# A decoder layer on eight cores: work of three engines re-dealt, five transfers in flight instead of three, new orders on every engine

**Profiler page.** The page is one execution under the profiler, slowest core; times in us unless marked ns, Lnnn a source line. Parts: engine busy times, 40 slices in busy tenths (PEclk is TensorE's granted clock), DMA queues, the critical chain, the costliest instruction groups (busy, mean ns, idle before and its releaser), DMA issues.

```text
span 196.7 us, 3832 instructions; the slowest of 8 cores (192.0 to 196.7 us)
## 1 busy us (share of the span) xinstructions
PE 178.9 (91%) x1088; PEld 148.7 (76%) x1088; DVE 155.8 (79%) x448; ACT 123.7 (63%) x360; POOL 94.4 (48%) x139
## 2 busy tenths in 40 slices
PE   5899889999999899999899989978988699999990
PEld 5564479798785578888788788967977589999970
DVE  0049656697999999999999999999998946775473
ACT  2346347696899989997998667677542423344330
POOL 2031057604465484687879457772751304513221
PEclk9999999999999999999999999999999969999997
DMA  5997999259900590630300000039500002000001
GB/s 134 251 230 217 265 285 301 118 155 274 318 3 2 165 347 26 199 122 3 107 0 0 5 2 0 0 67 358 167 5 0 0 9 101 2 2 0 3 0 53
DMA packets 6355, 21.12 MB, mean 107 GB/s; under 512 B 704, under 2 KB 1088, under 8 KB 6336
## 3 DMA queue, kind: packets, MB, share of 16 engines
q1 hardware_dynamic: 6336, 20.89, 34.5%
HBM read 20.62 MB, written 0.26 MB: 106 GB/s over the span
## 4 chain that ended last, share of the span: by engine, by line
PE 28%; DVE 22%; POOL 15%; DMA 15%; issue 14%; ACT 3%; POOLq 0%; SPq 0%; DVEq 0%; ACTq 0%
DMA raw<-in_q 6%; POOL head_rstd L1361 5%; PE region L561 5%; POOL probs L1373 4%; DMA raw<-in_qkv 3%; DMA raw<-in_ug 3%; PE region L683 3%; DVE head_stats L1640 3%; DVE catq L1727 2%; DMA raw<-in_kx 2%; PE turn L361 2%; DVE qn L1658 2%; PE p_last L639 2%; DVE fy L1588 2%; PE region L710 2%
## 5 line engine op out<-in xcount | busy, mean ns | idle before, releaser
L1088 ACT ACTIVATE probs<-cum,negmax 128x128 f32<-128x128 f32 x64 | 22.9, 385 | 10.4 <-DVE negmax L1688 10.3
L1373 POOL TENSOR_TENSOR probs<-probs,precip 128x512 f32<-128x512 f32 x16 | 19.2, 1204 | 16.0 <-DVE precip L1693 15.9
L1361 POOL TENSOR_TENSOR head_rstd<-head_rstd,half_neg 128x4 f32<-128x4 f32 x24 | 25.8, 1076 | 2.0
L1360 POOL TENSOR_SCALAR head_rstd<-head_stats 128x4 f32<-128x4 f32 x24 | 5.8, 244 | 30.0 <-DVE head_stats L1640 29.7
L561 PEld LDWEIGHTS region<-yt,raw 128*128 128x128 f32 x128 | 15.7, 192 | 4.0 <-DMA raw<-in_ug 3.0
L1397 POOL TENSOR_TENSOR part<-act,weight 128x128 f32<-128x128 f32 x16 | 7.5, 480 | 23.1 <-ACT act L1147 12.3
L561 PE MATMUL region<-yt,raw 128*128 128x128 f32 x128 | 16.3, 277 | 1.9 <-DMA raw<-in_ug 1.9
L1070 ACT ACTIVATE qn<-region,head_shift,head_rstd 128x128 f32<-128x128 f32 x40 | 15.6, 513 | 2.7 <-DVE head_shift L1648 2.2
L361 PE MATMUL turn<-ident,qn 128*128 128x128 f32 x96 | 14.5, 276 | 0.9 <-ACT qn L1070 0.6
L1088 ACT ACTIVATION_READ_ACCUMULATOR probs<-cum,negmax 128x1 f32 x64 | 14.3, 224 | 0.0
L361 PEld LDWEIGHTS turn<-ident,qn 128*128 128x128 f32 x96 | 11.1, 140 | 4.0 <-DVE qn L1658 1.3
(11 more groups left out here) (237 smaller groups left out, 537.3 us busy)
## 6 DMA issues: line engine op xcount, KB each, us to landing
raw<-in_q SPq DMA_DIRECT2D x8, 512.0 KB, 5.5
raw<-in_proj SPq DMA_DIRECT2D x8, 512.0 KB, 5.3
raw<-in_ug SPq DMA_DIRECT2D x4, 512.0 KB, 5.5
raw<-in_w SPq DMA_DIRECT2D x4, 512.0 KB, 4.3
raw<-in_vx SPq DMA_DIRECT2D x2, 512.0 KB, 5.0
raw<-in_kx SPq DMA_DIRECT2D x2, 512.0 KB, 5.9
raw<-in_out SPq DMA_DIRECT2D x2, 512.0 KB, 6.1
raw<-in_v SPq DMA_DIRECT2D x2, 512.0 KB, 6.3
```

The costliest lines, as they stand in the source:

```text
L1088: done = act.activation(probs[:, n % 2, h, :], p_score[:, h, :], ACT.Exp, bias=negmax[:, n % 2, h:h + 1], accum_out=psums[:, n % 2, h:h + 1])
L1361: pool.tensor_tensor(rstd, rstd, half_neg[:, 0:UNIT], ALU.pow).then_inc(rooted, 1)
L1373: pool.tensor_tensor(probs[:, n % 2], probs[:, n % 2], precip[:, n % 2, :].unsqueeze(2).to_broadcast([P, UNIT, P]), ALU.mult).then_inc(p_n ...
```

**Starting point.**

| | before |
|---|---|
| median of 3 runs | 199.12 us (198.59 to 208.61) |
| profiled execution | 198.49 us |
| span of the slowest core in it | 196.7 us |
| TensorE busy | 178.9 us (91%) |
| VectorE busy | 155.8 us (79%) |
| ScalarE busy | 123.7 us (63%) |
| GpSimd busy | 94.4 us (48%) |
| HBM read | 20.62 MB |

**Computes.**

```python
# x, ctx: (16, 128, 256) f32.  D = 256, 16 query heads, 8 key/value heads of 128
h = LN(x + mix(x))                    # rms, qkv, cumulative sums, y; u * silu(g) @ w_out.T
l = ln(h)                             # cross-attention block with fp8-rounded inputs
q, k, v, qx = [fp8(l / scale) @ w for w in (wq, wk, wv, wqx)]   # q, k, qx then normalised per head
kx, vx = split(ctx @ w_kv_x.T)        # kx normalised per head
core = softmax(q @ k.T * s) @ v ;  xout = softmax(qx @ kx.T * s) @ vx
cat = concatenate([core, xout])       # 32 heads of 128
h = LN(h + fp8(cat / smooth) @ wproj * scale)
out = LN(h + experts(h))              # 8 experts, top 2, rank 16 changes to W1 and W2
```

**Change tried.** The number of outstanding transfers goes from 3 to 5, with a new order of the transfers and new slots. ScalarE does `normalise` for seven units (7, 9, 10, 12, 13, 14, 15), as four activations with a scale, GpSimd for the other nine. VectorE adds all front sums and 14 of the 16 unit sums. VectorE makes 20 low halves instead of 27 and GpSimd 14 instead of 7; VectorE applies the statistics of 13 items instead of 9 and keeps one v block instead of four. `reciprocal` waits for the normalisation of two units before instead of one. The orders of all engines are new. Of them only GpSimd's and the tables of the attention are shown; the many lines of the others move calls.

```diff
-IN_FLIGHT = 3
+IN_FLIGHT = 5
...
-TRANSFERS = [("x", 0), ("qkv", 0), ("qkv", 1), ("vx", 0), ("ctx", 0), ("kx", 0), ("vec", 0), ("q", 1), ("q", 0), ("out", 0), ("ug", 0),
+TRANSFERS = [("x", 0), ("qkv", 0), ("qkv", 1), ("ctx", 0), ("vec", 0), ("kx", 0), ("vx", 0), ("q", 0), ("k", 0), ("ug", 1), ("ug", 0),
...
-    [("v", 0, 0), ("v", 0, 1), ("q", 6, 1), ("proj", 5, 0), ("proj", 4, 1), ("proj", 6, 1), ("proj", 6, 0)]}
+    ("proj", 4, 0)], "pool": [("q", 0, 0), ("q", 2, 0), ("k", 0, 1), ("k", 1, 0), ("v", 1, 0), ("q", 7, 1), ("proj", 5, 1), ("proj", 5,
+    0), ("proj", 2, 0), ("proj", 3, 1), ("proj", 6, 1), ("proj", 2, 1), ("proj", 3, 0), ("proj", 6, 0)]}
...
-APPLIED = {"dve": [("kx", 0, 0), ("k", 0, 0), ("q", 1, 0), ("q", 2, 0), ("k", 0, 1), ("k", 1, 1), ("q", 4, 1), ("q", 6, 0), ("kx", 1,
-    1)], "act": [("kx", 0, 1), ("q", 0, 0), ("k", 1, 0), ("q", 3, 0), ("kx", 1, 0), ("q", 0, 1), ("q", 1, 1), ("q", 2, 1), ("q", 4, 0),
-    ("q", 7, 0), ("q", 3, 1), ("q", 5, 0), ("q", 5, 1), ("q", 6, 1), ("q", 7, 1)]}
-KEPT_V = {"dve": [("vx", 1, 1), ("vx", 1, 0), ("v", 0, 1), ("v", 1, 1)], "act": [("vx", 0, 0), ("vx", 0, 1), ("v", 0, 0), ("v", 1, 0)]}
-CAT_SUMS = {"dve": [0, 2, 3, 4, 5, 6, 8, 9, 13, 14, 15], "pool": [1, 7, 10, 11, 12]}
-FRONT_SUMS = {"dve": [(0, 0), (1, 0), (1, 1)], "pool": [(0, 1)]}
+APPLIED = {"dve": [("kx", 0, 1), ("kx", 0, 0), ("k", 0, 0), ("q", 1, 0), ("q", 2, 0), ("k", 0, 1), ("q", 1, 1), ("k", 1, 1), ("q", 7,
+    0), ("q", 4, 1), ("q", 5, 1), ("q", 6, 0), ("kx", 1, 1)], "act": [("q", 0, 0), ("k", 1, 0), ("q", 3, 0), ("kx", 1, 0), ("q", 0, 1),
+    ("q", 2, 1), ("q", 4, 0), ("q", 3, 1), ("q", 5, 0), ("q", 6, 1), ("q", 7, 1)]}
+KEPT_V = {"dve": [("vx", 1, 0)], "act": [("vx", 0, 0), ("vx", 0, 1), ("vx", 1, 1), ("v", 0, 0), ("v", 0, 1), ("v", 1, 0), ("v", 1, 1)]}
+CAT_SUMS = {"dve": [0, 1, 2, 3, 4, 5, 8, 7, 9, 10, 11, 13, 14, 15], "pool": [6, 12]}
+NORMALISED = {"dve": [], "act": [7, 9, 10, 12, 13, 14, 15], "pool": [0, 1, 2, 3, 4, 5, 6, 8, 11]}
+FRONT_SUMS = {"dve": [(0, 0), (0, 1), (1, 0), (1, 1)], "pool": []}
...
+        def wait_normalised(eng, n):
+            for by, units in NORMALISED.items():
+                if n in units:
+                    eng.wait_ge(p_normed[by], units.index(n) + 1)
...
+                def normalise(act, n):
+                    act.wait_ge(recip_done, n + 1)
+                    for h in range(UNIT):
+                        done = act.activation(probs[:, n % 2, h, :], probs[:, n % 2, h, :], ACT.Copy, scale=precip[:, n % 2, h:h + 1])
+                    done.then_inc(p_normed["act"], 1)
...
                 def reciprocal(dve, n):
                     dve.wait_ge(exp_done, n + 1)
-                    wait(dve, p_normed, n - 1)
+                    if n >= 2:
+                        wait_normalised(dve, n - 2)
...
@@ gpsimd, the middle of the attention @@
                 normalise(pool, 6)
                 split_low(pool, ("proj", 5), 0)
-                head_root(pool, ("q", 4, 1))
-                normalise(pool, 7)
-                split_low(pool, ("proj", 4), 1)
+                split_low(pool, ("proj", 2), 0)
                 head_root(pool, ("q", 6, 0))
                 head_root(pool, ("q", 5, 1))
+                split_low(pool, ("proj", 3), 1)
+                split_low(pool, ("proj", 6), 1)
+                split_low(pool, ("proj", 2), 1)
                 normalise(pool, 8)
-                normalise(pool, 9)
+                split_low(pool, ("proj", 3), 0)
+                head_root(pool, ("q", 7, 1))
+                split_low(pool, ("proj", 6), 0)
                 head_root(pool, ("kx", 1, 1))
-                normalise(pool, 10)
                 head_root(pool, ("q", 6, 1))
+                cat_add(pool, 6)
```

More of the change, by code:

```diff
@@ L91 @@
-FRONT_SUMS = {"dve": [(0, 0), (1, 0), (1, 1)], "pool": [(0, 1)]}
-TURNS = [("x",), ("ctx",), ("y", 0), ("y", 1), ("in", 0), ("kx", 0, 1), ("kx", 0, 0), ("q", 0, 0), ("k", 0, 0), ("q", 1, 0), ("in", 1),
[3 rows of a table removed]
+TRANSFERS = [("x", 0), ("qkv", 0), ("qkv", 1), ("ctx", 0), ("vec", 0), ("kx", 0), ("vx", 0), ("q", 0), ("k", 0), ("ug", 1), ("ug", 0),
+    ("out", 0), ("q", 2), ("ug", 2), ("ug", 3), ("out", 1), ("q", 1), ("v", 0), ("q", 3), ("vx", 1), ("v", 1), ("k", 1), ("kx", 1),
+    ("q", 7), ("w1", 0), ("q", 4), ("w1", 1), ("q", 6), ("proj", 0), ("q", 5), ("a2", 0), ("proj", 4), ("proj", 2), ("proj", 5),
+    ("proj", 1), ("proj", 6), ("proj", 3), ("b1", 0), ("w2", 1), ("proj", 7), ("w2", 0), ("low", 0)]
@@ new lines @@
+SLOTS = [-1, 2, 1, -1, -1, 9, 11, 7, 0, 10, 2, 4, 8, 5, 12, 9, 6, 7, 3, 2, 1, 11, 0, 3, 5, 1, 4, 8, 6, 9, 10, 11, 12, 2, 1, 7, 8, 8, 9,
+    1, 7, 11]
+SPLIT = [("q", 0), ("k", 0), ("q", 2), ("q", 1), ("v", 0), ("q", 3), ("k", 1), ("v", 1), ("q", 4), ("q", 7), ("q", 5), ("proj", 5),
+    ("q", 6), ("proj", 6), ("proj", 2), ("proj", 3), ("proj", 4)]
+LOWS = {"dve": [("q", 0, 1), ("k", 0, 0), ("v", 0, 0), ("q", 2, 1), ("q", 1, 1), ("q", 1, 0), ("q", 3, 0), ("q", 3, 1), ("k", 1, 1),
+    ("v", 0, 1), ("v", 1, 1), ("q", 4, 0), ("q", 4, 1), ("q", 5, 1), ("q", 7, 0), ("q", 5, 0), ("q", 6, 1), ("q", 6, 0), ("proj", 4, 1),
+    ("proj", 4, 0)], "pool": [("q", 0, 0), ("q", 2, 0), ("k", 0, 1), ("k", 1, 0), ("v", 1, 0), ("q", 7, 1), ("proj", 5, 1), ("proj", 5,
+    0), ("proj", 2, 0), ("proj", 3, 1), ("proj", 6, 1), ("proj", 2, 1), ("proj", 3, 0), ("proj", 6, 0)]}
@@ L858, in _ @@
-                turn_heads(pe, ("q", 5, 0))
-                project(pe, ("kx", 1, 1))
+                turn_heads(pe, ("q", 4, 1))
+                project(pe, ("kx", 1, 1))
+                score(pe, 8)
+                turn_heads(pe, ("q", 5, 0))
+                weigh(pe, 6)
+                turn_heads(pe, ("q", 7, 0))
+                project_out(pe, 2)
                 score(pe, 9)
                 turn_probs(pe, 7)
+                project(pe, ("q", 7, 1))
+                turn_probs(pe, 8)
@@ L873, in _ @@
                 weigh(pe, 8)
-                turn_heads(pe, ("q", 5, 1))
-                project(pe, ("q", 7, 1))
+                turn_probs(pe, 10)
                 project_out(pe, 5)
-                turn_probs(pe, 10)
                 score(pe, 12)
+                turn_heads(pe, ("kx", 1, 1))
+                project_out(pe, 6)
+                turn_probs(pe, 11)
+                weigh(pe, 9)
+                score(pe, 13)
                 turn_heads(pe, ("q", 6, 1))
-                weigh(pe, 9)
@@ L920, in _ @@
                 base(pe, 2)
+                down(pe, 0)
                 plain(pe, 3)
+                down(pe, 1)
+                change(pe, 2)
                 base(pe, 3)
-                down(pe, 0)
-                down(pe, 1)
                 expert_out(pe, 0)
-                change(pe, 2)
-                change(pe, 3)
                 turn_xt(pe, 1)
                 expert_out(pe, 1)
-                plain(pe, 4)
+                change(pe, 3)
                 route(pe, 1)
                 down(pe, 2)
-                down(pe, 3)
+                plain(pe, 4)
                 base(pe, 4)
                 plain(pe, 5)
+                down(pe, 3)
+                change(pe, 4)
+                base(pe, 5)
                 expert_out(pe, 2)
-                base(pe, 5)
-                turn_mask(pe, 0, 1)
-                change(pe, 4)
                 expert_out(pe, 3)
@@ L972, in _ @@
                 change(pe, 11)
-                expert_out(pe, 9)
+                low_out(pe, 0)
+                turn_choice(pe, 1)
                 down(pe, 10)
                 plain(pe, 12)
+                base(pe, 12)
+                down(pe, 11)
+                expert_out(pe, 9)
                 plain(pe, 13)
-                base(pe, 12)
+                base(pe, 13)
+                change(pe, 12)
                 expert_out(pe, 10)
-                down(pe, 11)
-                base(pe, 13)
-                low_out(pe, 0)
-                change(pe, 12)
                 expert_out(pe, 11)
@@ L988, in _ @@
                 plain(pe, 15)
+                down(pe, 13)
                 base(pe, 15)
-                down(pe, 13)
+                change(pe, 14)
                 expert_out(pe, 12)
-                change(pe, 14)
                 change(pe, 15)
                 expert_out(pe, 13)
-                turn_choice(pe, 1)
                 down(pe, 14)
@@ L1174, in _ @@
                 gate(act, 7)
-                head_apply(act, ("kx", 0, 1))
+                split_high(act, ("q", 1))
                 gate(act, 8)
-                split_high(act, ("k", 0))
-                split_high(act, ("q", 3))
-                gate(act, 9)
-                gate(act, 10)
-                scale_in(act, 0, 0)
-                gate(act, 11)
-                split_high(act, ("k", 1))
-                scale_in(act, 0, 1)
-                keep_heads(act, ("kx", 0, 1))
+                gate(act, 9)
+                split_high(act, ("v", 0))
+                scale_in(act, 0, 0)
+                gate(act, 10)
```

(178 more changed lines are left out.)

492 lines of the change are left out of this document (221 added, 271 removed), and 12 rows, old and new, of tables (PROJECTED, TURNS).

**Outcome.** Run time went down by 3.1%.

The changed kernel takes 193.04 us (median of 4 runs, 192.21 to 193.31). The ratio to the kernel before is 0.969, 95% interval [0.9645, 0.9736]: 6.1 us less than 199.12 us.

What follows compares the result with a forecast made beforehand. The prediction took VectorE to bound attention from about 50 to 145 us. From 199.1 us, -2.5 for VectorE and -1 for transfers gave about 195.6, set at 196.0 for new in-order queues; range 192.5 to 200.5 us.

Steps and rivals of the forecast that it cites:

- the term for VectorE: Attention stage, VectorE: instructions taken away and added, counted at their earlier durations, leave about -2.5 us in the full stage.
- What bounds the stage: Attention stage, about 50 to 145 us: VectorE is the bound, busy 19.54 of 20 us from 80 to 100 us.
- the early head application: One of four added head normalisations on VectorE (together +6.4 us), placed early, where VectorE has gaps.
- That GpSimd's work would stay about the same: GpSimd: normalisations -8.4 us, four sums about -4.8, seven more low halves about +14, together near zero.
- A unit's normalisation on ScalarE: ScalarE, mostly after 100 us, where it has gaps: 1.1 us per unit, estimated from 0.29 us per 128-column instruction.
- The transfers: First 20 us: five in flight fill some of the 20% that the DMA engines are idle, worth 1 us.
- The tail: After 150 us: it is TensorE's, and the change hardly touches it.
- The way to the slower side: GpSimd's longer low halves delay units and head roots, ScalarE's copies delay exponents: 204 us; slower by over 2%, chance 0.12.

**Why the prediction held, and which of its terms were wrong.**

The forecast was 196.0 us in a range of 192.5 to 200.5, with 0.45 for faster by over 2%. The kernel took 193.04 us. Side and range held; the gain was 6.1 us instead of 3.1. That the range held is in part luck: the term for VectorE stood for work counted, and the saving that came has another cause, which the prediction did not name.

**What bounds the stage.** The prediction took VectorE as the bound from 50 to 145 us. That held: before, it is busy 19.48 of 20 us from 120 to 140 us, and from the first to the last of the 16 row maxima (the first step after a unit's scores) the time fell by 4.0 us when its busy time fell by 5.5. In five of the seven kernels that were run besides, the length of that stretch followed its busy time there to within 0.2 us, measured from the kernel with the same orders. It did not with the seven units moved to ScalarE in the old orders (2.8 us less busy, 0.5 us longer), nor quite with nine idle wide multiplications on GpSimd (6.1 us more busy, 7.5 us longer). What moved ahead of and behind that stretch is told below.

**The sum over VectorE's work was the step that failed.** It counted instructions at their durations of before and wrote -2.5 us for the full stage, though the items it lists add up to -0.4 us, and to -2.0 without the early head application. And it took durations as fixed. VectorE's busy time fell by 5.4 us, and clip, exponent and step, which the change neither adds nor takes away, account for 5.5 us (23.2 to 17.7 us for 60 instructions). The items that were counted cancel out: four head applications more are +6.4 us, seven low halves less -6.0, three v blocks less -2.1, four sums more +2.5, turned heads -0.8.

**The main cause** of the shorter time is that GpSimd moves far fewer 128x512 tiles through SBUF beside VectorE's operations from SBUF to SBUF in the last third of the attention. Such an operation, begun while GpSimd works on a wide tile, mostly lasts until that one ends: before, a clip of 0.28 us lasted 1.12 us beside a normalisation, and 11 of 13 clips, exponents and steps so begun ended 0.14 to 0.16 us after GpSimd's operation. The change takes seven of these normalisations off GpSimd where it counts; from 120 to 140 us GpSimd is busy 3.99 us instead of 13.13, and from the eleventh to the last row maximum it is 22.6 us instead of 28.1. With only the seven units put back on GpSimd the kernel took 199.0 us, all of the gain lost; VectorE was busy 4.8 us more, mostly in the sum and the last step of the rounding, which its new order lays beside them, and in the stretch of the units it was idle no longer than with them on ScalarE. With nine idle multiplications of 128x512 added to GpSimd in the changed kernel, from about 123 us on, it took 198.8 us; with nine powers of 128x4 in their place, about as long and as many, 193.2 us. The Trainium skill, "SBUF — State Buffer", section "Who interferes with whom", says that the two engines share a pair of ports under an exclusive lock, and that a VectorE instruction with at most one SBUF input, outside the two-port modes, doesn't contend. By the second part, the trace agrees: operations that read PSUM kept 0.68 us beside wide GpSimd work. By the first, whoever starts first holds the pair for the whole instruction; the nine powers, 1.07 us each, held nothing that can be seen (clip 0.276 us, sum 0.420 us), so for these powers the measurement decides.

**That GpSimd's work would stay about the same** was right as a sum (94.4 to 95.1 us busy), and misled. What counts is not how much it works but beside what: its low halves, 14 us more than before, all lie before 117 us, and with them there clip, exponent and step of the changed kernel have means of 0.29 to 0.31 us.

**A unit's normalisation on ScalarE** was put at 1.1 us from instructions of 0.29 us; four of them took 1.28 us as they overlap (0.43 us each from start to end). Near enough. That the units alone would help can be read into the prediction, and is wrong: with only the seven units moved in the old orders the kernel took 201.3 us, 0.7% more than before. VectorE's busy time fell by 2.4 us and it waited 2.9 us for weighed values behind ScalarE. The orders made for the seven units are part of the gain, though alone, with the units on GpSimd and three transfers, they took 1.4% more than the kernel before. That kernel needs 56.2 us behind the last row maximum instead of 53.1; another place for the seven units in GpSimd's order was not tried, so what the orders cost by themselves stays open.

**The transfers** were the second cause and were undersized: 1 us expected. With three outstanding instead of five and all else as changed the kernel took 196.2 us, 3.2 us more; five outstanding in the kernel before, with nothing else, brought 0.7%. The term looked at one core's DMA share. The time is the slowest core's, and with five the first row maxima of the eight cores lie within 1.3 us of each other, with three within 4.6 us. Part of that is TensorE's clock: on the latest core with three it is 0.83 from 10 to 20 us, where TensorE was busy 7.31 of 10 us, and 1.00 on the others. The prediction's reason, the same five large blocks ahead of the first gate weights, is true of their number only: one block of q and one of the output weights gave way to one of k and the second gate block.

**The tail** was said to be hardly touched: it became 1.0 us longer (54.1 us after the last row maximum). **The way to the slower side**, GpSimd's longer operations holding up its own queue, did not show: from the second to the eleventh row maximum it was 52.6 us instead of 54.3. Only from the first to the second was it longer, 9.0 us instead of 5.7; no run shows why.

**What to carry to other kernels.**

- When VectorE is the bound, look at the longest instance of its short SBUF-to-SBUF operations beside the shortest. A mean of 0.44 us where the shortest is 0.28 is time lost to GpSimd's wide operations, and here it was won back by giving seven of those to ScalarE. VectorE's PSUM reads kept their length beside them, so laying the wide work there should help too, which was not tried as such. Nine powers of 128x4 on GpSimd cost nothing.
- Work moved to another in-order engine needs an order made for it; moved alone, it saved 2.4 us of VectorE's busy time and brought 2.9 us of waiting for weighed values.
- With eight cores, judge a change of the transfers by the spread of the cores at the first step that needs the data, not by one core's DMA share.

**What the runs showed of the hardware beyond that.**

- With nine wide multiplications in a row on GpSimd (1.16 us each) VectorE's operations with two SBUF inputs grew most: the last step of the rounding from 0.685 to 1.466 us, the sum from 0.420 to 1.198 us.
- TensorE pays as well: in the run with the wide operations it was busy 0.03 us from 126 to 130 us, where VectorE was held up; its granted clock was then 0.50 from 130 to 136 us, the lower of its two levels (1.2 of 2.4 GHz). Over 119 to 135 us that makes 0.84, with TensorE busy 11.41 of 16 us:

```profile
119.00:135.00 16.00, 11.41 (x68) 10.47 (x67) 15.78 (x28) 11.14 (x42) 12.44 (x12) 0.84 0.23 83
```

  In the changed kernel it was busy 19.92 of 20 us from 120 to 140 us at 1.00. The collision is thus not VectorE's cost alone: of the 7.4 us by which the stretch of the 16 units is longer than with the narrow powers, VectorE's busy time is 5.9 us, and 1.5 us is a wait for TensorE's weighed values.
